# Cross-attention: the own keys of two batches transposed together

### What does this kernel compute?

```python
q = rms_norm((x @ wq).reshape(B, L, 16, 128), q_norm_w)        # L = 64
k = rms_norm((x @ wk).reshape(B, L, 4, 128), k_norm_w)
v = (x @ wv).reshape(B, L, 4, 128)
k_ctx = rms_norm((h_ctx_kv @ wk_ctx).reshape(B, T, 4, 128), k_norm_w)   # T = 128
v_ctx = (h_ctx_kv @ wv_ctx).reshape(B, T, 4, 128)
q, k = rotary(q), rotary(k)
k_full = repeat(concat([k_ctx, k], axis=1), 4, axis=2)
v_full = repeat(concat([v_ctx, v], axis=1), 4, axis=2)
probs = softmax(einsum('bhqd,bhkd', q, k_full) / sqrt(128) + causal_mask_on_own_keys)
out = (probs @ v_full).reshape(B, L, 2048) @ wo
```

### Which lines change?

The probabilities of both batches now stand side by side in one buffer of 384 columns, each in the slice of its batch: [context 0 | own 0 | own 1 | context 1]. One transpose of the 128 middle columns turns the own keys of both batches, so a step has 1 transpose for each of two pairs of heads in the turn of batch 0 (its context) and 2 in the turn of batch 1 (own keys of both, its context). The copy of batch 0 by ScalarE has 256 columns and not 512; that of batch 1 by VectorE still has 512. The product of the own keys of batch 0 with VS moves from values(s, 0) to values(s, 1), behind the transposes of the keys of step s+1. The key columns of batch 0 and 1 are laid out in the same order, so that the own keys of both are adjacent.

```diff
--- before.py
+++ after.py
@@ -322,9 +322,9 @@
         KT = [sb(f"KT{j}", [P, 2, KEYS]) for j in range(2)]
         VS = [sb(f"VS{j}", [P, 2, HD]) for j in range(3)]
         VC = [sb(f"VC{j}", [P, 2, HD]) for j in range(3)]
-        PR = [sb(f"PR{b}", [P, 2, KEYS]) for b in range(2)]
+        PR = sb("PR", [P, 2, 2 * KEYS])
         nmax, rsum, rinv = ([sb(f"{n}{b}", [P, 2]) for b in range(2)] for n in ("nmax", "rsum", "rinv"))
-        PT = [sb(f"PT{b}", [P, 2, REP * LEN]) for b in range(2)]
+        PT = [sb(f"PT{b}", [P, 1 + b, REP * LEN]) for b in range(2)]
         OT = sb("OT", [P, 2, REP, P], F32R)
 
         J = [k.ps(f"J{j}", [P, BANK]) for j in range(2)]
@@ -363,8 +363,7 @@
 
 
 
-        SELF = (slice(0, LEN), slice(CTX, KEYS))
-        CKEY = (slice(LEN, KEYS), slice(0, CTX))
+        SELF = (slice(CTX, KEYS), slice(0, LEN))
 
         CT_TILE = [slice(t * 2 * CTX, (t + 1) * 2 * CTX) for t in range(NT)]
 
@@ -440,15 +439,16 @@
             def exps(s, b):
                 act.wait_ge(nmax_full[b], s + 1)
                 if s:
-                    act.wait_ge(T_full[b], t_use["p", s - 1, b][1] + 1)
+                    act.wait_ge(T_full[1], t_use["p", s - 1, 1][1] + 1)
                 for pair in range(2):
-                    act.activation(PR[b][:, pair, :], S[b][:, pair, :], ACT.Exp, bias=nmax[b][:, pair:pair + 1],
+                    act.activation(PR[:, pair, b * KEYS:(b + 1) * KEYS], S[b][:, pair, :], ACT.Exp, bias=nmax[b][:, pair:pair + 1],
                                    accum_out=rsum[b][:, pair:pair + 1]).then_inc(exp_full[b], 1)
 
             def normalise(s, b):
                 act.wait_ge(rinv_full[b], s + 1)
+                keys = slice(b * KEYS, (b + 1) * KEYS)
                 for pair in range(2):
-                    done = act.activation(PR[b][:, pair, :], PR[b][:, pair, :], ACT.Copy, scale=rinv[b][:, pair:pair + 1])
+                    done = act.activation(PR[:, pair, keys], PR[:, pair, keys], ACT.Copy, scale=rinv[b][:, pair:pair + 1])
                 done.then_inc(pr_full[b], 1)
 
             def context_split(t):
@@ -468,7 +468,7 @@
                 act.wait_ge(T_full[bank], n + 1)
                 if s:
                     act.wait_ge(pv_done[0], s)
-                act.activation(PT[0][:], T[bank][:, :].rearrange("p (a n) -> p a n", a=2), ACT.Copy).then_inc(T_read[bank], 1)
+                act.activation(PT[0][:, 0, :], T[bank][:, 0:REP * LEN], ACT.Copy).then_inc(T_read[bank], 1)
                 if s + 2 < XA_STEPS:
                     project_q(s + 2)
                     project_context(s + 2)
@@ -803,10 +803,9 @@
             def k_turn(s):
                 pe.wait_ge(qn_full, 2 * s + 2)
                 bank = refill(pe, t_use["k", s], T_read)
-                for b in range(2):
-                    pe.transpose(T[bank][:, b * KEYS + CKEY[b].start:b * KEYS + CKEY[b].stop], qn[s % 2][:, 5 + b, :], ident[:])
-                own = T[bank][:, 0:2 * KEYS].rearrange("p (r l) -> p r l", l=LEN)[:, ::5, :]
-                pe.transpose(own, qn[s % 2][:, 4, :], ident[:]).then_inc(T_full[bank], 1)
+                for head, at in ((5, 0), (4, CTX), (6, KEYS + LEN)):
+                    mm = pe.transpose(T[bank][:, at:at + P], qn[s % 2][:, head, :], ident[:])
+                mm.then_inc(T_full[bank], 1)
 
             def scores(s):
                 for use in (t_use["q", s], t_use["k", s]):
@@ -824,20 +823,23 @@
             def p_turn(s, b):
                 pe.wait_ge(pr_full[b], s + 1)
                 bank = refill(pe, t_use["p", s, b], T_read)
-                for part, col in ((0, CKEY[b].start), (1, (0, LEN)[b])):
+                for part, col in enumerate(((0,), (KEYS + LEN, CTX))[b]):
                     for pair in range(2):
-                        mm = pe.transpose(T[bank][:, part * 256 + pair * P:part * 256 + (pair + 1) * P],
-                                          PR[b][:, pair, col:col + P], ident[:])
+                        mm = pe.transpose(T[bank][:, part * 256 + pair * P:part * 256 + (pair + 1) * P], PR[:, pair, col:col + P], ident[:])
                 mm.then_inc(T_full[bank], 1)
 
             def values(s, b):
 
                 bank, n = t_use["p", s, b]
                 pe.wait_ge(T_read[bank], n + 1)
-                if b == 0 and s:
-                    pe.wait_ge(ot_full, s)
-                pe.matmul(PO[:, b, :], VC[s % 3][:, b, :], PT[b][:, 0, :], start=True, stop=False)
-                pe.matmul(PO[:, b, :], VS[s % 3][:, b, :], PT[b][:, 1, :], start=False, stop=True).then_inc(pv_done[b], 1)
+                if b == 0:
+                    if s:
+                        pe.wait_ge(ot_full, s)
+                    pe.matmul(PO[:, 0, :], VC[s % 3][:, 0, :], PT[0][:, 0, :], start=True, stop=False).then_inc(pv_done[0], 1)
+                else:
+                    pe.matmul(PO[:, 0, :], VS[s % 3][:, 0, :], PT[1][:, 1, :], start=False, stop=True)
+                    pe.matmul(PO[:, 1, :], VC[s % 3][:, 1, :], PT[1][:, 0, :], start=True, stop=False)
+                    pe.matmul(PO[:, 1, :], VS[s % 3][:, 1, :], PT[1][:, 1, :], start=False, stop=True).then_inc(pv_done[1], 1)
 
             def run(s):
                 g, t = step(s)
```

### Where does the old version spend its time?

How to read it: one execution, slowest core, us unless ns; L and a number is a source line. 1 busy time by engine, 2 the same in 40 slices (tenths; PEclk the granted TensorE clock), 3 DMA queues, 4 the chain that set the end, 5 groups by cost and what they waited for, 6 DMA issues and landing times. The chain is left out here.

```text
span 301.6 us, 5544 instructions; the slowest of 8 cores (299.7 to 301.6 us)
## 1 busy us (share of the span) xinstructions
PE 261.8 (87%) x1902; PEld 232.9 (77%) x1902; DVE 184.5 (61%) x417; ACT 182.6 (61%) x573; POOL 157.9 (52%) x182
## 2 busy tenths in 40 slices
PE   5496888899899696888967999999998699999994
PEld 4375777688788595444546999999997689999993
DVE  3677778767677536688984344434443446677762
ACT  3455785876976675798911466555554376566531
POOL 3399585976876531124422276776556125444342
PEclk9969999999999899999999999999999999999999
DMA  6997852440243011100000202333334515563001
GB/s 147 296 344 255 131 185 72 127 141 5 70 147 106 27 49 44 50 2 0 0 0 2 70 3 74 107 98 92 104 107 144 120 36 173 164 191 120 2 0 35
DMA packets 9882, 28.95 MB, mean 96 GB/s; under 512 B 1184, under 2 KB 2592, under 8 KB 9632
## 3 DMA queue, kind: packets, MB, share of 16 engines
q1 hardware_dynamic: 9024, 26.16, 28.7%
q0 software_dynamic: 688, 2.39, 3.7%
q10 hardware_dynamic: 144, 0.07, 0.1%
HBM read 29.13 MB, written 0.26 MB: 97 GB/s over the span
## 5 line engine op out<-in xcount | busy, mean ns | idle before, releaser
L115 POOL TENSOR_TENSOR w_low<-w_raw,w_high 128x1024 fp32r<-128x1024 f32 (+1 forms) x23 | 51.4, 2236 | 13.7 <-ACT w_high L110 12.7
L110 ACT ACTIVATE w_high<-w_raw 128x1024 fp32r<-128x1024 f32 (+1 forms) x53 | 50.3, 950 | 6.5 <-DMA w_raw<-w_attn_dram 6.5
L115 DVE TENSOR_TENSOR w_low<-w_raw,w_high 128x768 fp32r<-128x768 f32 (+1 forms) x30 | 38.3, 1278 | 7.2 <-ACT w_high L110 7.2
L1572 POOL TENSOR_TENSOR me_HH<-me_hw,me_HH 128x256 fp32r<-128x256 f32 x25 | 22.2, 888 | 37.0 <-ACT me_HH L1474 36.9
L126 PE MATMUL sa_J<-sa_HT,w_high 128*128 128x256 f32 x128 | 24.7, 291 | 0.9 <-DVE sa_HT L1267 0.9
L1311 POOL TENSOR_TENSOR sa_PR<-sa_PR,sa_rinv 128x256 f32<-128x256 f32 x16 | 9.8, 614 | 27.6 <-DVE sa_rinv L1244 27.6
L1029 DVE TENSOR_TENSOR_SCAN ss_state<-ss_decay,ss_BX 128x512 f32<-128x512 f32 x16 | 19.4, 1215 | 5.0 <-ACT ss_decay L986 4.5
L126 PE MATMUL me_ACC<-w_high,me_HH 128*128 128x256 f32 x100 | 22.2, 285 | 0.2
L1055 POOL TENSOR_TENSOR ss_cs<-ss_cy 128x256 f32<-128x256 f32 x14 | 10.2, 726 | 21.8 <-DVE ss_cy L1016 21.8
L1474 ACT ACTIVATE me_HH<-me_hw 128x256 fp32r<-128x256 f32 x25 | 10.4, 418 | 18.1 <-DVE me_hw L1539 17.7
L126 PE MATMUL xa_J<-w_high,xa_XT 128*128 128x256 f32 (+1 forms) x60 | 19.8, 383 | 1.3 <-DVE xa_XT L532 0.9
(11 more groups left out here) (255 smaller groups left out, 862.0 us busy)
## 6 DMA issues: line engine op xcount, KB each, us to landing
w_raw<-w_attn_dram SPq DMA_DIRECT2D x28, 512.0 KB, 5.5
w_raw<-w_moe_dram SPq DMA_DIRECT2D x25, 384.0 KB, 3.7
sel_e<-sel_e_dram POOLq DMA_DIRECT2D x1, 1408.0 KB, 6.4
sel_bc<-sel_bc_dram POOLq DMA_DIRECT2D x1, 768.0 KB, 9.6
xa_ctx_raw<-ctxT_dram SPq DMA_DIRECT2D x2, 256.0 KB, 8.7
plain<-plain_dram SPq DMA_DIRECT2D x1, 324.0 KB, 17.8
X<-x_dram SPq DMA_DIRECT2D x2, 128.0 KB, 6.6
xa_tab<-rope_norm_dram SPq DMA_DIRECT2D x1, 256.0 KB, 6.6
```

The source lines that it names most:

```text
L110: act.activation(self.part(HI, j), self.raw(j), ACT.Copy).then_inc(self.rounded, 1)
L115: engine.tensor_tensor(self.part(LO, j), self.raw(j), self.part(HI, j), ALU.subtract).then_inc(self.ready(j)[0], 1)
L1572: pool.tensor_tensor(HH[i % 2][:, LO], hw[i % 2][:], HH[i % 2][:, HI], ALU.subtract).then_inc(hh_full, 1)
```

### What were the times without the change?

| what | before |
|---|---|
| time, median of 3 runs | 304.62 us (304.57 to 308.07) |
| span of the profiled execution, slowest core | 301.6 us (cores 299.7 to 301.6) |
| TensorE busy | 261.8 us, 87% |
| VectorE busy | 184.5 us, 61% |
| ScalarE busy | 182.6 us, 61% |
| GpSimd busy | 157.9 us, 52% |

### What was expected?

The prediction took a loop through VectorE to bound cross-attention steps 0 to 5, with TensorE's next keys waiting for VectorE's copy. Sum: 304.6 + 2.6 (moved product) - 0.5 (steps 6 and 7) = 306.7 us, range 304.4 to 308.4.

### What happened to the run time?

New time over old: 1.011, so slower.

| what | before | after |
|---|---|---|
| time, median of 16 runs each | 305.36 us | 308.86 us |
| ratio of after to before | | 1.011, 95% interval 1.0091 to 1.0129 |
| span of the profiled execution, slowest core | 301.6 us | 306.5 us (cores 303.4 to 306.5; this execution's own time: 308.75 us) |
| TensorE busy | 261.8 us | 265.0 us |

The medians are over all runs, while the ratios, and the mean spans given further down, leave out those runs in which some cores stood out as slow at a lower clock (3 of 24 of the kernel before in a second set of runs, and 3 of 10 of the kernel without the moved product, whose median falls from 305.63 to 304.79 us without them).

A forecast was written before the change was run, and what follows sets the result against it.

The forecast's parts named there:

- the loop of steps 0 to 5: Cross-attention: VectorE's w_low, its copy of batch 1's probabilities, next keys, batch 1 products, output copy, split, maxima and softmax set the pace.
- steps 6 and 7: End of cross-attention, without projections: 0.2 us for transposes, up to 0.3 us for ScalarE's copy in step 6, together -0.5 us.
- the product of batch 0's own keys: Cross-attention steps 0 to 5: now behind the wait for VectorE's copy, it delays the output's copy 0.43 us each, +2.6 us.
- The saved transposes and the smaller copy: Ahead of the wait for VectorE's copy: about 0.21 us a step and half of a 0.59 us copy, no gain in steps 0 to 5.
- only lengthen a wait: Steps 0 to 5: both savings just extend TensorE's existing wait for VectorE's copy of batch 1; no time change.
- The rival: Cross-attention: VectorE's w_low starts or runs earlier, TensorE becomes the pace, 302.6 us; no separate chance, faster by over 2% 0.02.

### Why the prediction came out too low: the loop of steps 0 to 5 right, steps 6 and 7 wrong

The forecast was slower by 2.1 us, 306.7 us, with 308.4 us as its upper bound. The change cost 3.5 us, 308.86 us. It was added up from 304.6 us, the median of three runs; sixteen runs of the kernel before give 305.36 us, so 0.7 us of the miss of 2.2 us lies in the start. Half of it lies in the last steps, as told below.

**The main cause: the product of batch 0's own keys moved behind the wait that sets the pace.** TensorE's transposes of the next keys wait for VectorE's copy of batch 1's probabilities, and all that stands behind them delays the output, its split on VectorE, the maxima and the next softmax. With this move alone, and all 8 transposes of probabilities in a step kept, the kernel took 308.97 us, 1.38% over the kernel before; with the whole change but without this product it took 305.63 us, a ratio of 0.9998. The step's period grew from 11.23 to 11.66 us, by the 0.43 us that was forecast from the spacing of two products. (A period is the time from VectorE's maxima in one step of cross-attention to those in the next.)

**The saved transposes and the smaller copy give nothing: right for steps 0 to 5.** They lie ahead of the wait. The transposes' loads went from 0.42 to 0.20 us a turn and ScalarE's copy from 0.59 to 0.38 us, and TensorE's wait ahead of the keys went from 1.51 to 2.16 us in step 1; with the product moved and nothing saved it was 1.94 us. With and without the saving the periods were 11.66 and 11.67 us.

**The step that failed: steps 6 and 7 were credited with 0.5 us.** The forecast took their path to go through the transposes and ScalarE's copy, since those steps have no projections, and let the moved product cost nothing there. In step 6 of the kernel before, on a core at full clock, VectorE's copy ends at 104.12 us and the keys start at 104.27 us; TensorE came to them at about that moment, so no idle time was on record. A tie is a bound for whoever gets faster: the time that was to be gained is there, 0.53 us, but TensorE spends it waiting for VectorE's copy. With the saving and without the product the period of step 6 stayed at 9.52 us, against 9.51. With TensorE's clock held at 1.00 by idle multiplications in its waits, in both kernels, the period of step 6 grew by 0.43 us like the six others (9.51 to 9.94 us), and the last stretch by 0.18 us. The term is +0.6 us and not -0.5 us, 1.1 us of the miss. With the clock held the whole change comes to 92.38 - 89.18 = 3.20 us from the first maxima to the end of cross-attention.

**What was left out: the clock.** The forecast said that both gains "only lengthen a wait". The longer wait was not free. TensorE's granted clock was 1.00 on all cores in step 1 before; with the change it fell to 0.50 on 5 of 8 cores behind a wait of about 2.15 us, and the period there was 14.8 to 15.5 us on those and 13.4 us on the others. In step 6 it fell on 4 of 8 cores before and on all 8 after; there a period with a fall took 10.7 to 11.1 us, without one 9.51 us in the kernel before and 9.94 us in the changed one. With the waits filled by idle multiplications the changed kernel gained 308.86 - 306.71 = 2.2 us, the one before 305.14 - 303.64 = 1.5 us. The clock's share of the loss in the time would be the difference of these, 0.7 us, or 0.4 us by the distances of the kernels (3.5 and 3.07 us); both are smaller than the intervals of the ratios, about 1 us wide, and so its size in the time stays open. On an average core it is clearer: the mean span over all cores grew by 4.1 us with the change and by 2.9 us with the waits of both kernels filled, so about 1.2 us of it, give or take 0.2 us, went with the falls. That the falls in step 1 come with the longer wait is shown: the kernel without the moved product, which has the longer wait and nothing added behind it, had them on 6 of 8 cores, the kernel with the product moved and nothing saved (1.94 us of wait) on 5 of 8, and none of the filled ones had any. The falls in step 6 are not explained by the wait alone: without the product they were on 3 of 8 cores, and with it, with or without the saving, on all 8. These counts are from one execution of each kernel; over the runs the mean granted clock was 0.984 before, 0.977 with the change, 0.978 without the product and 0.987 to 0.988 with the waits filled.

**The rival**, that w_low starts earlier and TensorE becomes the pace, did not come: VectorE's w_low took 2.65 to 2.68 us in step 2 before and after, on all cores but one of the changed kernel, and the wait ahead of the keys grew. On that one core, behind a fall of the clock, it took 1.22 us, but the wait shrank only to 0.30 us and didn't vanish.

### What carries over to other kernels?

Ask of each piece of work that a change touches whether it stands ahead of the wait that ends last or behind it: work removed ahead of it was worth nothing here, since the wait only grew, and work moved behind it cost its whole length in every turn of the loop but the last. With 0.2 us of transposes saved ahead and 0.43 us put behind, a step became 0.43 us longer. Where no wait is on record, compare the end of the releaser with the start of the one released before calling that engine free: an engine that arrives just in time is bound as well.

### What did the runs show of the hardware that was not expected?

- Multiplications whose results nobody reads, put into TensorE's waits, made the kernel before a little faster: 303.64 us, ratio 0.9952 (0.9926 to 0.9978). They kept its granted clock at 1.00 in step 6, where it had fallen on 4 of 8 cores.
- With the same fillers the clock fell elsewhere: on 6 of 8 cores of the changed kernel the part behind cross-attention took 184.7 to 185.2 us and on 3 of 8 of the one before 184.3 to 185.2 us, against 183.3 to 183.9 us in the same kernels without fillers. On core 7 of the changed kernel the granted clock was 0.70 between 123 and 128 us, in the selective scan, where it had been 1.00 without fillers. That the fillers cause it is not shown: one core of the kernel without the moved product, which has none, took 185.0 us there too.
- Cores that run the same program do not fall together. In step 1 of the changed kernel the waits were 2.14 to 2.17 us on all eight; five fell, three did not, and of these three two had fallen in step 0.
